# Matmuls with unread results in TensorE's order: first conditioning attention and three stage heads

## The diff under test

A helper issues a product of `ident` with 512 columns of the constants into a bank, so many times; nothing reads what it leaves there. It is called once in each of the steps 1 to 12 of the first pair's conditioning attention (12 products), nine times after stage A, eight times after stage C, and five times after stage D. The calls behind a stage come after a wait for the named bank's earlier contents to be drained.

```diff
+        def pe_hold_clock(b, times):
+
+            for _ in range(times):
+                nc.tensor.matmul(b[:, :], ident, const[:, 0:512], start=True, stop=True)
+
         def A_pe(it, ffn, cond, tail):
 
             lag = lag_of(ffn)
             for t_ in range(STEPS_A + lag):
                 u, v = ffn_unit(t_), cond_unit(t_)
+                if cond and not ffn and 1 <= t_ <= 12:
+                    pe_hold_clock(bank[4], 1)
                 if tail and t_ == 11:
                     pe_rank(it)
...
             A_run(pe, A_pe)
+            drained(pe, Af, PAIRS - 1, "logit")
+            pe_hold_clock(bank[7], 9)
             pe.wait_ge(expert_w_loaded, 16 * 2 * E0)
             pe.wait_ge(tile_e_ready, 1)
...
             pe.wait_ge(l1_loaded, 16 * 12)
+            drained(pe, C, STEPS - 1, ("hT", 2))
+            pe_hold_clock(bank[4], 8)
             D_run(pe, D_pe)
+            drained(pe, Db, PAIRS - 1, ("qT", 1))
+            pe_hold_clock(bank[4], 5)
             F_run(pe, E_pe, F_pe)
```

## The program it belongs to

```python
x = x + _L0_ffn_ref(_L0_cond_ref(x, cond_1[:, None, :], ...), ...)    # x: 8 sequences x 128 rows x 256
x = x + _L1_ffn_ref(_L1_cond_ref(x, ..., itok_Bx257_0_4111, itok_B_37_3939), ...)
...
# _L0_cond_ref: causal attention, 16 heads of 16, then Wo
# _L0_ffn_ref:  rmsnorm, rope attention (16 heads, 4 key heads of 128), residual,
#               rmsnorm, 8 experts of 512, the best 2 of each row, residual
# _L1_cond_ref: q, k, v with rmsnorm and rope, new keys and values written into a paged cache,
#               attention over a window of 128 cache places, then Wo
# _L1_ffn_ref:  8 experts of 128 with gelu, the best 2, and a shared expert of 256
```

## Where the time went without the edit

| what | value |
|---|---|
| time, median of 3 runs | 856.17 us (853.17 to 868.74) |
| span of the profiled execution | 851.3 us |
| PE busy | 725.7 us (85%) |
| PEld busy | 498.2 us (59%) |
| DVE busy | 498.1 us (59%) |
| ACT busy | 300.1 us (35%) |
| POOL busy | 300.4 us (35%) |
| mean granted TensorE clock | 0.920 of full |

### Its profile

The page is one execution under the profiler, slowest core; times in us unless marked ns, Lnnn a source line. Parts: engine busy times, 40 slices in busy tenths (PEclk is TensorE's granted clock), DMA queues, the critical chain, the costliest instruction groups (busy, mean ns, idle before and its releaser), DMA issues. The chain is left out here.

```text
span 851.3 us, 12185 instructions
## 1 busy us (share of the span) xinstructions
PE 725.7 (85%) x3210; PEld 498.2 (59%) x3211; DVE 498.1 (59%) x1748; ACT 300.1 (35%) x985; POOL 300.4 (35%) x298
## 2 busy tenths in 40 slices
PE   4969899999999999889359999983726999899997
PEld 3547677676767777667236666651213566657565
DVE  2434776378746776557427777752755746455464
ACT  0425465366535563544101111111312251523312
POOL 0222653242223222510377775007867113031110
PEclk9689799999999999999679999996775999899799
DMA  8896000000000000104713221113101000000000
GB/s 305 294 385 223 1 1 1 13 2 1 1 27 0 0 0 24 59 2 149 245 51 105 55 60 51 39 38 86 38 26 51 7 0 1 14 0 13 0 12 13
DMA packets 44947, 50.99 MB, mean 60 GB/s; under 512 B 8366, under 2 KB 37563, under 8 KB 44642
## 3 DMA queue, kind: packets, MB, share of 16 engines
q1 hardware_dynamic: 40002, 43.96, 15.6%
q0 software_dynamic: 4896, 6.47, 2.9%
HBM read 34.79 MB, written 16.52 MB: 60 GB/s over the span
## 5 line engine op out<-in xcount | busy, mean ns | idle before, releaser
L793 POOL TENSOR_TENSOR swapped<-swapped,const 128x512 f32<-128x512 f32 x40 | 50.6, 1271 | 113.1 <-ACT swapped L738 113.0
L1052 PE MATMUL bank<-experts_w_w,xT 128*128 x184 | 88.8, 607 | 2.1 <-DVE xT L1094 2.1
L395 PE MATMUL bank<-normedT,ffn_wq_wo 128*128 128x256 f32 x256 | 64.8, 400 | 2.9 <-DVE ffn_qT L573 2.6
L798 POOL TENSOR_TENSOR kv_new<-kv_new,kv_old 128x512 f32<-128x512 f32 x32 | 33.2, 1039 | 95.8 <-DVE kv_old L691 95.8
L429 PE MATMUL bank<-ffn_wq_wo,ffn_oT 128*128 128x256 f32 x256 | 62.8, 388 | 0.7 <-ACT ffn_oT L779 0.7
L1540 POOL TENSOR_TENSOR probs<-probs,ffn_row_inv 128x512 f32<-128x512 f32 x24 | 24.9, 1039 | 104.7 <-DVE ffn_row_inv L1745 104.7
L703 ACT ACTIVATE probs<-probs,neg_max 128x128 f32<-128x128 f32 x128 | 49.8, 390 | 30.9 <-DVE neg_max L524 29.4
L395 PEld LDWEIGHTS bank<-normedT,ffn_wq_wo 128*128 128x128 f32 x256 | 48.4, 197 | 19.3 <-issue 9.1
L1820 ACT ACTIVATE probs<-masked_scores,neg_max 128x256 f32<-128x256 f32 x64 | 31.9, 500 | 71.4 <-DVE neg_max L1716 71.3
L703 ACT ACTIVATE kv_new<-kv_new,kv_old 128x128 f32<-128x128 f32 x128 | 49.8, 390 | 14.8 <-DVE kv_old L524 14.3
L429 PEld LDWEIGHTS bank<-ffn_wq_wo,ffn_oT 128*128 128x128 f32 x256 | 46.0, 190 | 10.7 <-issue 3.6
(11 more groups left out here) (254 smaller groups left out, 1623.6 us busy)
## 6 DMA issues: line engine op xcount, KB each, us to landing
routed_rows<-kv_old SPq DMA_DIRECT2D x17, 512.0 KB, 7.2
experts_w_w<-in_w SPq DMA_DIRECT2D x16, 512.0 KB, 10.2
ffn_wq_wo<-in_w SPq DMA_DIRECT2D x8, 512.0 KB, 5.8
x_in<-routed_rows SPq DMA_DIRECT2D x23, 128.0 KB, 2.0
expert_rows<-cond_v_masked SPq DMA_DIRECT2D x23, 128.0 KB, 1.7
ffn_wq_wo<-in_wq SPq DMA_DIRECT2D x1, 2048.0 KB, 10.4
ffn_wq_wo<-in_wo SPq DMA_DIRECT2D x1, 2048.0 KB, 15.7
x_in<-in_x SPq DMA_DIRECT2D x4, 256.0 KB, 6.4
```

Source lines behind the costliest of these rows:

```text
L395: last = nc.tensor.matmul(b[:, i * 256:(i + 1) * 256], w, xnT[:, k, :], start=(k == 0), stop=(k == KC - 1))
L793: g.tensor_tensor(sw, sw, sin_b.unsqueeze(1).broadcast_to([P, 4, P]), ALU.mult).then_inc(sin_ready, 1)
L798: g.tensor_tensor(pr, pr, cinv[:, n % 3, :].unsqueeze(2).broadcast_to([P, 4, P]), ALU.mult)\
L1052: last = te.matmul(b[:, :], rowsT[:, k % 2, q, :], w13[:, w, bass.ds(e, 1), q, :], start=(q == 0), stop=(q == KC - 1))
```

## Forecast, written ahead of the run

It took TensorE's short dependent steps, at half clock after pauses, as the limit where the change acts. Terms of about -1, -2, 0 and perhaps -1 us summed to -4 us, so 852 us, with 845 to 859 holding 8 in 10.

## Timing with the edit

New time over old: 1.0114, so slower.

Four executions of the changed kernel took 861.59 to 866.84 us, median 862.82; four of the kernel before took 853.17 to 870.09, median 862.45. The ratio is 1.0114, 95% interval 1.0082 to 1.0145. Ratios here compare only executions within 1.5% of the fastest of the same kernel, because one and the same kernel also has longer executions at a lower granted clock; medians and ranges are over all executions. This first ratio therefore rests on four executions against two.

A forecast was written before the change was run, and what follows sets the result against it.

The forecast's parts named there:

- Sum: -4 us: Whole kernel: the gains forecast at the four places with added products total 4 us, 0.5%, so 852 us.
- First pair, "-1 us": First pair's conditioning attention: slow steps gain near 2 us, quick ones lose some 3, next projections gain up to 3; about -1.
- Expert stage, "-2 us": Expert stage's start: nine products fill the 11.61 us wait; first eight projections start at full clock, saving about 2 of 5.92.
- Stage of the gathered rows, "0": Gathered-rows stage: second projection already ran at full clock and GpSimd's gathers bound it, so 0.
- Head of the last stage, "-1 us": Last stage's start: half clock at 645 to 650, GpSimd also occupied 4.00 of 5 us; shorter first scores give perhaps -1 us.
- The strongest way to the other side: Added products at half speed, 1.9 us each: about 12 us more in first pair, 2 at last stage; 868 us; no separate chance.

## Afterwards

### Why the prediction was wrong

The prediction was 852 us, 4 below the median of before, as the sum of four terms, one for each place where products were added. The main cause of the 1.1% first measured is none of them. It is TensorE's half clock in the three passes of the last stage (one pair's experts of layer 1 in each, beside the attention of the next pair), which the change does not touch: 10.06 of the 10.8 us between the two traced executions lie there (142.80 us of passes before, 152.86 after); the other executions of the first result were not traced. When four more products with unread results per pass held the clock at 1.00, the passes took 136.25 us without the change and 136.26 with it. And the half clock comes and goes with the same program: ten further executions of the changed kernel took 853.83 to 869.63 us, with passes of 148.25 us in the traced one, and 27 further ones of the kernel before 849.08 to 876.13; the ratio was then 1.0029 (0.9974 to 1.0084). So the change makes no difference that these runs can tell from none, and the first 1.0114 is mostly which executions happened to be taken. The median of the ten alone, 858.51 us, would have lain in the forecast range of 845 to 859, and that would have been luck.

The step that failed is "Sum: -4 us". It puts everything that the change does not touch at nothing, without a reason, and takes the median of before as a fixed base. In place of nothing the untouched passes measured 10.06 us in the first pair of traces, and the base itself moved from 856.17 to 862.45 us with one more execution. Why the clock falls in a given pass of a given execution stays open.

The Trainium skill, page "TensorE: Matmul & The Clock Gate", section "Part 1: The HAM clock gate", says that the monitor of TensorE's activity runs freely, not started by the kernel, so that the same kernel meets it differently from run to run. The traces agree that the same program does: passes of 50.83, 56.06 and 45.97 us in one execution of the changed kernel and 50.85, 53.05 and 44.35 in another; that the free-running monitor is the reason, no run here shows. The same section puts the price of ramping up, of the slow products at a kernel's start, below 1% of a typical span. That is not the price met here: the half clock comes back in mid-kernel, and executions of one unchanged kernel differed by 3.2% (849.08 to 876.13 us) with mean granted clocks of 0.925 and 0.898.

Term by term:

- First pair, "-1 us" (slow steps shortened, quick steps lengthened, and the next pair's first projections spared their half clock): the mechanism was right, and the size cannot be told from these traces. With the twelve products the mean clock of the first 60 us was 1.00 in three traces and 0.97 in the fourth, against 0.77 to 0.88 without, and a step took 3.69 us, less than the 4.1 forecast. But there are steps of 3.09 us that become 3.69 as well, and the second pair starts at 61.42 to 62.31 us with the products against 60.44 and 60.77 in the two quickest traces without, 0.7 to 1.9 us later. What follows gives part of it back: the next pair's first projections ran at full clock throughout in one of the four traces, and the second ones start at 66.09 to 69.13 us with the products and at 66.99 to 72.45 without. In none of the four traces with the products did the half clock last as long as in two of the four without, where the second pair starts at 64.01 and 66.86 us; so few traces show no more than that.
- Expert stage, "-2 us" (the clock held through the wait for the routed rows, and the first projections quicker for it, on the path): the nine products fitted into the wait as forecast. In the first traced execution the clock fell again about 1 us into the projections (5.39 us instead of 5.92); in the three other traces with these products it held, and they took 3.69 or 3.70. They are on the path: TensorE stayed 2.2 us ahead for fifteen row tiles. Then a VectorE step that otherwise takes 1.28 us met an addition of GpSimd early and took 4.41, where it had taken 1.92 before; TensorE waited 1.80 us for it, and the lead was gone. The stage took 150.08 to 150.48 us with the products, 0.29 to 0.84 less than the 150.77 to 150.92 of three of the four traces without (156.59 in the fourth). What the term had wrong is that time won at the head of the stage is kept to its end.
- Stage of the gathered rows, "0": right. 61.22 us before, 60.96 after, up to the first scores.
- Head of the last stage, "-1 us": wrong in sign. The clock was up at 640 us and down again by 650, and from the first scores to the first output projection it took 27.01 us against 25.57; with the heads' products alone 33.05.

The strongest way to the other side, that the products run at half speed in front of needed work for 868 us, did not happen either: in the first pair they ran at full speed, but for a single one of 1.91 us in the four traces.

### What to carry to other kernels

Before a change of a few microseconds is forecast, ask how far executions of the unchanged kernel lie apart, and where in the trace the granted clock fell: a single trace is one draw. Here products with unread results paid in the passes, where TensorE itself bounds the work (busy 138.8 of 140 us with the clock held; 136.25 us against 142.80). Ahead of a wait they paid less: the clock can be lost again before the work is through (one of four traces of the expert stage), and a lead can be lost further on, where it moves another engine's step to a worse moment. So follow a lead to the end of its stage, not only to the next landmark. To tell a change's own effect from the clock's, hold the clock in the untouched stage in both kernels and compare landmarks stage by stage: here that brought 10 us of difference in the passes down to 0.01.

### What the runs showed of the hardware that was not expected

Half clock can last while PE counts as busy all the time. In the trace after, PE is busy 5.00 of 5 us in each window from 745 to 765 us at a granted clock of 0.50, doing score products of 32 rows, transposes and small projections; with the heads' products alone the same happened at the head of the last stage from 655 until beyond 670 us. Lifting the clock a few microseconds ahead of such a stretch did not keep it up: it rose at 640 us with the five products and was at 0.60 or less in the window from 645, in the trace after and with the heads' products alone. Whether the change shifts the odds of a fall in the passes stays open: the first pass lasted 50.8 us in both traces of the changed kernel without held passes, and 46.19 and 59.02 in the two of the kernel before.

A VectorE step that started while an addition of GpSimd ran (4.53 us) ended 1.1 us after that addition, whether it had started 1.2 or 3.7 us into it (and so took 4.41 or 1.92 us); apart from the addition it took 1.28.
